# fp32 probabilities with one product a block, the first half's attention in column halves, and reordered instruction lists in a one-core transformer block

### What does this kernel compute?

```python
h = _layernorm(x) * (1 + ca) + sa
kv_latent = h @ W_to_kv.T
c = kv_latent @ W_compress.T
ch = layernorm(c) * ln_gamma + ln_beta
q, (k, v) = rope(ch @ W_q_comp.T), split(ch @ W_kv_comp.T)   # k with rope too
attn = softmax(causal(q @ k.T * scale))
z = (attn @ v) @ W_comp2lat.T
x = x + ga * (z @ W_to_kv + z @ W_out_res.T + b_out_res)
h = _layernorm(x) * (1 + cb) + sb
Wg, Wu, Wd = dequant(gate), dequant(up), dequant(down)       # MLP_DIM 2048
x = x + gb * ((gelu(h @ Wg.T) * (h @ Wu.T)) @ Wd.T)
```

### What does the change do?

The probabilities are kept once, as fp32 in PF with a ring of four blocks, and VS is fp32 too; one fp32 product a block takes the place of three, and the second exponential, PL and the low part of V are gone. For the first half gamma and beta, the q and k projection, the rotation and the selection of keys go in column halves, and keys go ahead of queries. ScalarE makes the second half's norms and half of the first half's second norm. The gate's floor takes three operations for four. Transposes of maxima start one by one. Nineteen idle products are taken out, and all lists are reordered.

```diff
-RING = 3
+RING = 4
...
-        VS = sb("VS", [P, TILES, 2, P], F32R)
+        VS = sb("VS", [P, TILES, P])
...
-        PH = sb("PH", [P, RING, HALF], F32R)
-        PF = under("PF", [P, RING, HALF])
-        PL = sb("PL", [P, RING, HALF], F32R)
+        PF = sb("PF", [P, RING, HALF])
...
+        def columns(h):
+
+            return [slice(0, HALF // 2), slice(HALF // 2, HALF)] if h == 0 else [slice(0, HALF)]
...
+            def norm1_h1():
+
+                act.wait_ge(shift_ready[N_LN1 + 1], 1)
+                act.wait_ge(t1_done, 1)
+                for j in range(HT):
+                    act.activation(xn[:, j, :], xres[:, HT + j, :], ACT.Identity, bias=shift[:, N_LN1 + 1, j:j + 1],
+                                   scale=rstd[:, N_LN1 + 1, j:j + 1]).then_inc(x1n_ready, 1)
...
+            def norm2_h0():
+
+                act.wait_ge(shift_ready[N_LN2], 1)
+                act.wait_ge(t1_done, 2)
+                for j in (2, 3):
...
                     if k >= RING:
-                        act.wait_ge(*low_maker(k - RING))
                         act.wait_ge(pv_done, k - RING + 1)
-                    src = ps[:, 4 * h + b % 3, c0:HALF]
-                    act.activation(PF[:, k % RING, c0:], src, ACT.Exp, scale=SCALE).then_inc(p_full, 1)
-                    act.activation(PH[:, k % RING, c0:], src, ACT.Exp, scale=SCALE).then_inc(p_hi, 1)
+                    act.activation(PF[:, k % RING, c0:], ps[:, key_bank(h, b), c0:HALF], ACT.Exp,
+                                   scale=SCALE).then_inc(p_full, 1)
...
+                for cols in columns(h):
+                    dve.tensor_scalar(chT[:, cols], bank(4 * h + 3, HALF, 0, DC)[:, cols], a32[:, B_GAMMA:B_GAMMA + 1],
+                                      a32[:, B_BETA:B_BETA + 1], ALU.mult, ALU.add).then_inc(cht_ready, 1)
...
-            decode(1, 0, 2)
-            probs_low(dve, 0, 0, HT)
-            gamma_beta(1)
-            decode(1, 2, 3)
+            decode(1, 0, 3)
...
+                for c, cols in enumerate(columns(h)):
+                    pe.wait_ge(prod_ready, 2 * h + c + 1)
+                    keys = mm(bank(4 * h + 3)[:, cols], cst[:, C_SELK:C_SELK + P], prod[:, cols])
+                keys.then_inc(sel_done, 1)
+                mm(bank(4 * h + 2), cst[:, C_SELQ:C_SELQ + P], prod[:]).then_inc(sel_done, 1)
...
                 for j in range(HT):
+                    if h == 0:
+                        pe.wait_ge(s_max, j + 1)
                     i = HT * h + j
...
-                pe.wait_ge(p_hi, k + 1)
-                pe.wait_ge(*low_maker(k))
-                end = len(blocks(h)) - 1
-                for q, (v, p) in enumerate(((0, PH), (0, PL), (1, PH))):
-                    last = mm(ps[:, 4 * h + 3, c0:HALF], VS[:, b, v, :], p[:, k % RING, c0:], b == 0 and q == 0, b == end and q == 2)
-                last.then_inc(pv_done, 1)
+                pe.wait_ge(p_full, k + 1)
+                mm(ps[:, 4 * h + 3, c0:HALF], VS[:, b, :], PF[:, k % RING, c0:], b == 0, b == len(blocks(h)) - 1).then_inc(pv_done, 1)
...
+            def first_gate_up():
+
+                weights_ready(0)
+                pe.wait_ge(modb_ready, 2)
+                banks, w = unit_banks(0), [weights(a, 0) for a in range(2)]
+                for k in range(2):
+                    pe.wait_ge(h_hi, k + 1)
+                    for m in range(2):
+                        for a in range(2):
+                            mm(bank(banks[m]), w[a][:, k, m, 0:P], H[:, 0, 0, k, :], k == a == 0, False)
+                for m, done in enumerate((gate_done, up_done)):
+                    for k in range(2):
+                        pe.wait_ge(h_lo, k + 1)
+                        last = mm(bank(banks[m]), w[0][:, k, m, 0:P], H[:, 0, 1, k, :], False, k == 1)
+                    last.then_inc(done, 1)
...
-            key_scores(0, 0, 0)
-            key_scores(0, 1, 1)
-            key_scores(0, 2, 2)
-            stay_warm(4, 3)
+            stay_warm(5, 2)
+            for b, k in blocks(0):
+                key_scores(0, b, k)
             transpose_c(1)
-            key_scores(0, 3, 3)
-            attend(0, 0, 0)
-            attend(0, 1, 1)
-            attend(0, 2, 2)
-            attend(0, 3, 3)
-            stay_warm(4, 2)
+            for b, k in blocks(0):
+                attend(0, b, k)
...
-            stay_warm(4, 2)
             transpose2(0)
-            stay_warm(4, 5)
-            gate_up(0, later=False)
+            pe.wait_ge(v_ready, 2)
+            products(bank(5)[:, D:], [(silu[:, k:k + 1].to_broadcast([P, P]), wmod_sb[:, k, GB * D:(GB + 1) * D])
+                                      for k in range(KT)]).then_inc(gb_done, 1)
+            first_gate_up()
+            pe.wait_ge(gb_out, 1)
             scores(1, 0, 4)
```

More of the change, by code:

```diff
@@ L204, in build_block @@
         rstd_ready = [sem(f"rstd_ready{k}") for k in range(6)]
+        shift_ready = [sem(f"shift_ready{k}") for k in range(6)]
         x1n_ready = sem("x1n_ready")
-        x2n_ready = sem("x2n_ready")
+        x2n_ready, x2n_act = sem("x2n_ready"), sem("x2n_act")
         t1_done = sem("t1_done")
@@ L271, in pieces, with score_bank, key_bank, qk_bank @@
                     for j in range(HT) for c0 in range(0, P * (HT * h + j + 1), 512)]
[L273 to L285, removed]
+        def score_bank(h, q):
+            return 4 if (h, q) == (0, 3) else 4 * h + q % 4
+        def key_bank(h, b):
+            return 5 if (h, b) == (0, 3) else 4 * h + b % 3
+        def columns(h):
+            return [slice(0, HALF // 2), slice(HALF // 2, HALF)] if h == 0 else [slice(0, HALF)]
+        def qk_bank(h, c):
+            return (0, 2)[c] if h == 0 else 4
         def first_col(h, b):
@@ L301, in v_views @@
             v_ps = bank(4 * h + 1, HT * DC).rearrange("p (j d) -> p j d", j=HT).unsqueeze(2).to_broadcast([P, HT, 3, DC])
-            return v_ps, [VS[:, HT * h:HT * (h + 1), a, 0:QK].rearrange("p j (r d) -> p j r d", r=3) for a in range(2)]
+            return v_ps, VS[:, HT * h:HT * (h + 1), 0:QK].rearrange("p j (r d) -> p j r d", r=3)
         def inter_low(engine, n, b, later=True):
@@ L319, in before @@
         def before(n):
-            return n - 2 if n == 2 or n > PAIRS else n - 1
+            return n - 2 if n > PAIRS else n - 1
         block = ctx.enter_context(nc.Block())
@@ L354, in _, with gamma_beta_h1, norm2_h1 @@
             act.activation(silu_t[:, 0, :], c_sb[:], ACT.Exp, scale=-1.0).then_inc(silu_exp, 1)
+            def norm1_h1():
[4 more added lines that the diff above has]
+                                   scale=rstd[:, N_LN1 + 1, j:j + 1]).then_inc(x1n_ready, 1)
+            def gamma_beta_h1():
+                act.wait_ge(cht_done, 2)
+                act.wait_ge(qkv_done, 1)
+                act.activation(chT[:], bank(7, HALF, 0, DC), ACT.Identity, bias=a32[:, B_BETA:B_BETA + 1],
+                               scale=a32[:, B_GAMMA:B_GAMMA + 1]).then_inc(cht_ready, 1)
+            def norm2_h1():
+                act.wait_ge(shift_ready[N_LN2 + 1], 1)
+                act.wait_ge(t2_done, 1)
+                for j in range(HT):
+                    act.activation(xn[:, j, :].rearrange("p (e k) -> p e k", e=2),
+                                   xres[:, HT + j, :].rearrange("p (k e) -> p e k", e=2), ACT.Identity,
+                                   bias=shift[:, N_LN2 + 1, j:j + 1], scale=rstd[:, N_LN2 + 1, j:j + 1]).then_inc(x2n_act, 1)
+            def norm2_h0():
+                act.wait_ge(shift_ready[N_LN2], 1)
+                act.wait_ge(t1_done, 2)
+                for j in (2, 3):
+                    act.activation(xn[:, j, :].rearrange("p (e k) -> p e k", e=2),
+                                   xres[:, j, :].rearrange("p (k e) -> p e k", e=2), ACT.Identity,
+                                   bias=shift[:, N_LN2, j:j + 1], scale=rstd[:, N_LN2, j:j + 1]).then_inc(x2n_act, 1)
             def norm1_out(h):
@@ L363, in qk_high, with copy_v @@
             def qk_high(h):
-                act.wait_ge(sel_done, h + 1)
                 if h == 1:
                     act.wait_ge(qk_ready, 2)
-                for j in range(2):
+                for i, j in enumerate((1, 0)):
+                    act.wait_ge(sel_done, 2 * h + i + 1)
                     act.activation(qk_h[:, j, :], bank(4 * h + 2 + j), ACT.Copy).then_inc(qk_hi, 1)
-            def v_high(h):
+            def copy_v(h):
                 act.wait_ge(qkv_done, h + 1)
-                v_ps, (v_hi, _) = v_views(h)
-                act.activation(v_hi, v_ps, ACT.Copy).then_inc(v_hi_ready, 1)
+                v_ps, v = v_views(h)
+                act.activation(v, v_ps, ACT.Copy).then_inc(v_ready, 1)
             def max_rows(h):
@@ L408, in gate_b_row @@
                 act.wait_ge(gb_done, 1)
-                act.activation(gb_b[:], bank(2, D), ACT.Copy).then_inc(gb_out, 1)
+                act.activation(gb_b[:], bank(5)[:, D:], ACT.Copy).then_inc(gb_out, 1)
             def stage_h1(e):
```

(87 more changed lines are left out.)

89 lines of the change are left out of this document (41 added, 48 removed).

### Where does the old version spend its time?

How to read it: one execution, slowest core, us unless ns; L and a number is a source line. 1 busy time by engine, 2 the same in 40 slices (tenths; PEclk the granted TensorE clock), 3 DMA queues, 4 the chain that set the end, 5 groups by cost and what they waited for, 6 DMA issues and landing times.

```text
span 201.5 us, 2860 instructions
## 1 busy us (share of the span) xinstructions
PE 189.7 (94%) x1064; PEld 153.4 (76%) x1068; DVE 131.3 (65%) x266; ACT 76.8 (38%) x121; POOL 15.9 (8%) x22
## 2 busy tenths in 40 slices
PE   7998997998999989997999999999999999999990
PEld 2594655485777778886888888888888888888890
DVE  1887986898997789698486466464535283332434
ACT  2012317337358875252653343235222323223220
POOL 5422031710000000011000000000000000000000
PEclk9999999999999999999999999999999999999998
DMA  6995653000000000000000000000000020000003
GB/s 189 353 297 167 197 193 119 0 3 0 0 0 0 5 0 2 0 3 0 0 0 3 0 0 0 0 3 0 0 2 3 0 98 6 0 3 2 0 0 104
DMA packets 5499, 8.83 MB, mean 44 GB/s; under 512 B 525, under 2 KB 3629, under 8 KB 5486
## 3 DMA queue, kind: packets, MB, share of 16 engines
q1 hardware_dynamic: 5216, 8.46, 12.6%
q10 hardware_dynamic: 270, 0.20, 0.3%
HBM read 7.60 MB, written 1.05 MB: 43 GB/s over the span
## 4 chain that ended last, share of the span: by engine, by line
PE 83%; DVE 9%; ACT 3%; issue 2%; POOL 1%; DVEq 0%; ACTq 0%; POOLq 0%
PE ps L857 81%; DVE nmax_p L618 2%; DVE nmax L618 1%; PE ps L881 1%; DVE xnT L647 1%; DVE WL L265 1%; DVE wmod_sb L719 1%; ACT PF L388 1%; ACT PH L389 1%; DVE H L654 1%; DVE wmod_sb L709 1%; ACT L430 1%; POOL rstd L498 1%; ACT WH L424 1%; DVE xres L726 0%
## 5 line engine op out<-in xcount | busy, mean ns | idle before, releaser
L857 PE MATMUL ps<-H,WH 128*128 128x512 f32 x256 | 76.1, 398 | 2.7 <-issue 1.1
L857 PEld LDWEIGHTS ps<-H,WH 128*128 128x128 f32 x256 | 45.8, 188 | 12.7 <-issue 2.2
L857 PE MATMUL ps<-WH,IS 128*128 128x256 f32 x256 | 45.7, 282 | 0.0
L436 ACT ACTIVATE IS<-wmod_sb 128x512 fp32r<-128x512 f32 x32 | 20.2, 632 | 61.2 <-PE ps L857 50.4
L310 DVE TENSOR_TENSOR IS<-wmod_sb,IS 128x512 fp32r<-128x512 f32 x32 | 22.1, 690 | 30.6 <-ACT IS L436 30.0
L857 PEld LDWEIGHTS ps<-WH,IS 128*128 128x128 f32 x256 | 38.5, 188 | 2.5 <-issue 0.2
L857 PE MATMUL ps<-H,WL 128*128 128x512 f32 x128 | 40.4, 397 | 0.0
L709 DVE TENSOR_TENSOR wmod_sb<-ps,wmod_sb 128x512 f32<-128x512 f32 x32 | 22.0, 689 | 21.5 <-PE ps L857 20.7
L857 PEld LDWEIGHTS ps<-H,WL 128*128 128x128 f32 x128 | 24.1, 188 | 5.9
L430 ACT ACTIVATE wmod_sb<-ps 128x512 f32<-128x512 f32 x32 | 19.1, 596 | 18.4 <-PE ps L857 18.4
L857 PE MATMUL ps<-WL,IS 128*128 128x256 f32 x128 | 25.5, 280 | 0.0
(11 more groups left out here) (114 smaller groups left out, 165.3 us busy)
## 6 DMA issues: line engine op xcount, KB each, us to landing
W<-scales SPq DMA_DIRECT2D x8, 384.0 KB
xres<-x SPq DMA_DIRECT2D x2, 512.0 KB, 5.7
wmod_sb<-wmod SPq DMA_DIRECT2D x1, 1024.0 KB, 9.7
out<-xres SPq DMA_DIRECT2D x4, 256.0 KB, 2.2
W<-packed SPq DMA_DIRECT2D x8, 96.0 KB
wmod_sb<-wmod SPq DMA_DIRECT2D x1, 512.0 KB, 6.7
rope_sb<-rope SPq DMA_DIRECT2D x1, 512.0 KB, 11.4
cst<-consts SPq DMA_DIRECT2D x1, 322.0 KB, 4.7
```

The lines of the kernel that those rows point to most:

```text
L436: act.activation(IS[:, b, 0, :], inter[:, b, :], ACT.Copy).then_inc(i_hi, 1)
L857: return pe.matmul(o, lhsT, rhs, start=start, stop=stop)
```

### What were the times without the change?

| | |
|---|---|
| time, median of 3 | 204.03 us (203.75 to 204.08) |
| profiled execution | 203.25 us, span 201.5 us |
| TensorE products busy | 189.7 us (94%) |
| VectorE busy | 131.3 us (65%) |
| ScalarE busy | 76.8 us (38%) |
| GpSimd busy | 15.9 us (8%) |
| chain that ended last | TensorE 83%, VectorE 9%, ScalarE 3% |
| idle products recorded | 46, 14.2 us |
| subtractions for PL | 12, 6.4 us |

### What was expected?

TensorE was taken to bound the kernel from the first gate and up product at 46.48 us. First unit 4.9 us earlier, second half's attention 0.3 gained, decode perhaps 0.8: 204.0 - 6.0 = 198.0 us, range 195.0 to 201.5.

### Faster or slower?

The edit saved 3.3% of the run time.

| | before | after |
|---|---|---|
| time, median | 204.00 us (203.75 to 204.08) | 197.34 us (197.20 to 197.44) |
| ratio | | 0.967 (95% interval 0.966 to 0.969) |
| span of the profiled execution | 201.5 us | 195.4 us |

A forecast was written before the change was run, and what follows sets the result against it.

The forecast's parts named there:

- Column halves and keys first: First half's selection, ahead of the first unit: splitting into column halves, keys first, overlaps four formerly sequential steps, about 2 us.
- Maxima transposed one by one: Row maxima ahead of the first unit, 1.74 us in four steps: transposing products consume them one by one, 0.7 us gained.
- One pass a block in the first half: First exponential to last probability product, 4.8 us before: one pass a block and a ring of four gain 1.5 us.
- Norms shared with ScalarE and V's split dropped: Ahead of the first unit: sharing norms with ScalarE and not splitting V gain 0.7 us together.
- all that stands ahead of the first unit: First part of the sum: the first unit starts 4.9 us earlier, from the chain's gains together.
- Second half: Second half's attention: TensorE loses 1.3 us, but waits for the gelu (0.81 us) and low parts go; 0.3 us gained.
- The fp32 product: Second half's attention: one fp32 product costs about 0.9 us, against 0.7 us a full block for three rounded products.
- Decode: The decode moved earlier may return another 0.8 us.
- The way to slower, a lower granted clock: Before the first unit: dropping 19 idle products could lower TensorE's clock to 1.2 GHz, costing up to 10 us; slower 0.08.

### Why was the prediction right, and which terms were not?

The prediction was 198.0 us, 6.0 less than before; measured were 197.34, 6.66 less. The main cause is that the chain ahead of the second half's scores got 4.75 us shorter (it began 0.19 us later and ended 4.56 earlier); 0.52 of it was lost again behind VectorE's maxima, and the second half's attention gave as much back. The largest share of it with a run of its own is the dropped split of the first half's probabilities: with three products, the second exponential and VectorE's subtraction put back there alone, and six idle products holding TensorE's granted clock at 1.00, the kernel took 198.9 us, 1.56 more. The second large cause is weight group 4: with its decode, the second half's statistics and its norm at their old places the kernel took 199.59 us, 2.25 more, of which about 1.4 is the wait for these weights that the kernel before had too.

**Column halves and keys first: "about 2 us", were 0.76.** With whole blocks and queries first again the kernel took 198.1 us, 0.76 more. The step from the norm of c to the first scores went from 8.55 to 7.31 us, 1.24 less; whole blocks gave 8.00. The prediction counted an overlap of four steps. What came is that the selection starts 0.70 us sooner after the norm with halves than with whole blocks. The selection itself, the largest of the steps, multiplies as many columns as before and did not get shorter (1.88 us before, 1.98 now). And keys first bought nothing: from the selection to the first scores it is 3.84 us with keys first and 3.83 with queries first, because TensorE's own list fills that stretch and the last operand is ready 0.44 us before the scores.

**Maxima transposed one by one: 0.7 us, were 0.** From the first maximum to the copy of the transposed maxima it was 2.89 us (25.69 to 28.58) and is 2.85 (24.61 to 27.46). The products for the second half's c were put in front of these transposes in TensorE's list and hold it until 26.36 us; the last maximum is ready at 26.34. An earlier wait is worth nothing behind other work on an engine that runs its list in order.

**One pass a block in the first half: 1.5 us, were 1.56 by the run that puts the split back, and 2.24 by the trace.** The mechanism was right. From the first exponential to the copy of the result it went from 5.57 to 3.33 us; with the split put back, and idle products to hold the clock, it was 4.87. (The row at 34.66 us, which the prediction read as the last product, is the first of the last block's three; the last began at 34.91.) A ring of three in place of four costs 0.97 us (198.31 us), but all of it in the second half, so with one pass a block the fourth buffer is not what helped the first.

**Norms shared with ScalarE and V's split dropped: 0.7 us, were 0.05.** The first unit's input only moved with the rest (-3.36 us at the attention's result, -3.41 at the input). V's split had stood in a wait: it ended at 44.81 us, and the transposes that the next step also needs at 44.71. And ScalarE's two norms take 1.13 us where VectorE's two take 0.73, so the last of four ended 1.24 us after the first began, where it had been 1.37.

**Not priced at all: the order of the first unit.** Products with the first input half now start before the second is there, and all that need low input parts come last. With the usual order the kernel took 198.02 us, 0.68 more. TensorE was done with the first unit 1.19 us sooner by it, but VectorE, which has a decode in front of that unit's product, only 0.67. The prediction had 4.9 us for all that stands ahead of the first unit; its first product moved by 4.21 us, TensorE's end of it by 4.56 and VectorE's product of it by 4.04. That the sum came out nearly right is in part luck: three terms of it, 3.4 us together, gave about 0.8, and this order and what the split's removal gave beyond 1.5 us in the trace stood in for them.

**Second half: 0.3 us gained, were 0.52 in the attention and 0.0 from its scores to unit 4.** From the transposes of the maxima to unit 4, the first unit behind this attention, TensorE took 15.14 us before and 14.62 now. Another 0.52 us was lost ahead of that: the transposes moved by 4.04 us where the scores had moved by 4.56, because VectorE, which makes the maxima, set the pace there. The prediction counted TensorE's work and waits from the first unit on, and not what VectorE's list would hold back. The fp32 product costs TensorE about what was said: 0.86 us a full block, by twice the 0.43 us between the starts of its two instructions (66.32 and 66.75 us), against 0.70 for three fp32r products; over the eight blocks' widths about 1.0 us. The waits that went more than paid for it, among them 0.65 us for the gelu and one of 0.39 us for a low part. In the Trainium skill, "FP8 and Floating Point Precision" (section "TensorE Precision Notes") lists true fp32 as four passes through the array and "FP32 reduced precision" as a mode of its own; by that an fp32 product would be 4 x 0.234 = 0.94 us (an estimate from that page and the measured pitch), and the trace has 0.86. With the split put back in the second half TensorE did go through the stretch 0.5 us faster (14.10 us), and yet the kernel took 200.2 to 201.6 us: VectorE, busy with eight subtractions, reached the split of the result 2.0 us too late, behind the decodes that the changed order puts in front. (1.0 us of this run's loss was GpSimd making the parts of V beside VectorE.) So by this run what the one product gives there is time of VectorE, not of TensorE; what it is worth alone stays open.

**Decode: 0.8 us, were 1.42.** That is how much closer unit 8, the first with weight group 4, came to unit 4 (18.85 us before, 17.43 now). TensorE's wait of 1.12 us in front of unit 8 in the kernel before was labelled "issue" in the trace; the low parts of group 4 ended on VectorE at 91.66 us, and the product started at 91.77. The prediction put a figure on the earlier decode without naming this wait.

**The way to slower, a lower granted clock,** did not come: it is 1.00 in all of the stretch. (By its own figures, 198.0 us and up to 10 more, it would have ended at up to 208 us, not at 206.) That it was a real risk the split shows: with it put back and no idle products in front of the first half's products with V, TensorE waited 1.59 us, ran at half clock (0.50 from 32 to 34 us), and the kernel took 200.35 us in place of 198.9. The change could drop 19 idle products because it shortened the waits that they stood in: the longest wait of TensorE that its rows show from 14 to 46 us is 0.88 us. This is argued from the traces; no run dropped them alone.

Five undone parts, the ring of three among them, cost 0.76 (halves and keys), 0.68 (the first unit's order), 1.56 (the first half's split), 0.97 (the ring) and 2.25 (weight group 4), together 6.22 of the 6.66 us. About 0.8 of the 2.25 is a wait that the kernel before did not have, so some 1.2 us are left. The lists' other moves (V's products behind the selection, 0.55 us by the trace) and the old ring meeting the split (0.7, the 2.24 less the 1.54 that the split explains) would make that up, but they were argued from the traces, not shown by runs. Nor need parts that are put back one at a time add up to the whole, and what the dropped split gave in the second half has no clean figure.

### What carries over to other kernels?

A split of an fp32 operand into rounded and low part is cheap on TensorE (0.70 against 0.86 us a block here) and was expensive on the other engines: in a latency chain, count the second pass and the subtraction's place in the other engine's list, not the matmul time. When an engine is freed, move the next thing that TensorE will wait for forward in its list, or little comes of it; when one engine gains, look for the engine that then sets the pace (here VectorE, which kept 0.52 us of what TensorE had gained); and find what a wait labelled "issue" ended on by looking at which engine finished something just before it. Price a step by when its last input arrives: three of the steps here, keys first, the maxima one by one and V's split, shortened work that stood in a wait for something else.

### What did the runs show of the hardware?

- TensorE's granted clock fell to half, 0.50 from 32 to 34 us, after a wait of 1.59 us (TensorE was busy 0.41 us from 30 to 32), and six idle products in that wait kept it at 1.00. A 512-column fp32r product then came every 0.43 us in place of 0.23. In the Trainium skill, "TensorE: Matmul & The Clock Gate" (Part 1, the HAM clock gate) has the array at 1.2 GHz by default and at 2.4 GHz when busy; the trace agrees on the two levels, by the pitch of the products.
- GpSimd's subtraction of two SBUF operands (2.40 us) delayed a VectorE subtraction of two SBUF operands: the pair of weight subtractions took 2.82 in place of 1.82 us. In the Trainium skill, "SBUF — State Buffer" (section "Who interferes with whom") says that the two engines share a port pair with an exclusive lock, and that a VectorE instruction with two SBUF inputs contends with a GpSimd instruction that reads SBUF; the trace agrees, with 1.0 us. VectorE's maxima over PSUM ran at their usual time beside GpSimd (1.80 us for four against 1.81).
